# Loading a block's expert register ahead of the row transposes instead of ahead of the up projection

**Profile.** How to read it: one execution, slowest core, us unless ns; L and a number is a source line. 1 busy time by engine, 2 the same in 40 slices (tenths; PEclk the granted TensorE clock), 3 DMA queues, 4 the chain that set the end, 5 groups by cost and what they waited for, 6 DMA issues and landing times.

```text
span 323.5 us, 8333 instructions
## 1 busy us (share of the span) xinstructions
PE 278.2 (86%) x2942; PEld 204.7 (63%) x2942; DVE 215.9 (67%) x581; ACT 179.0 (55%) x388; POOL 117.3 (36%) x168
## 2 busy tenths in 40 slices
PE   4663988999989989989989998689998998988782
PEld 4342756757667767767767765455666666887671
DVE  3503681483796796796796797826788464599985
ACT  1431627657875975876876864655444765431330
POOL 8431151213244153153253686500010000288762
PEclk9895598999999999999999999779999999999998
DMA  7539410069298087099282133121132211123111
GB/s 225 221 69 343 155 25 3 3 161 294 47 282 211 11 288 201 8 284 279 45 238 45 58 112 88 45 80 46 57 97 84 81 64 54 34 59 88 55 48 43
DMA packets 27737, 37.45 MB, mean 116 GB/s; under 512 B 3441, under 2 KB 23345, under 8 KB 27697
## 3 DMA queue, kind: packets, MB, share of 16 engines
q1 hardware_dynamic: 26290, 33.95, 35.4%
q0 software_dynamic: 1152, 2.75, 2.9%
q10 hardware_dynamic: 256, 0.23, 0.3%
HBM read 20.54 MB, written 11.73 MB: 100 GB/s over the span
## 4 chain that ended last, share of the span: by engine, by line
PE 46%; issue 20%; DVE 19%; POOL 9%; ACT 3%; DMA 1%; POOLq 0%; SPq 0%; DVEq 0%; ACTq 0%
DVE mx L1056 6%; PE pa L491 5%; PE ppv L613 4%; PE pu L590 4%; PE ps L626 4%; PE pu L721 3%; PE pa L563 2%; PE pa L540 2%; POOL grouped L1388 2%; PE pa L511 2%; DVE wex_l L1288 2%; PE pa L529 2%; PE pu L768 2%; PE pu L599 2%; PE pd L788 2%
## 5 line engine op out<-in xcount | busy, mean ns | idle before, releaser
L1056 DVE TENSOR_REDUCE mx<-pu 112x1 f32<-112x375 f32 x112 | 56.4, 540 | 8.1 <-PE pu L590 7.9
L884 ACT ACTIVATE pr<-ps 125x448 f32<-125x448 f32 x96 | 47.5, 544 | 10.4 <-PE ps L626 8.0
L590 PE MATMUL pu<-kp,qp 128*112 128x375 f16 x112 | 34.2, 356 | 6.5 <-DVE mx L1056 4.6
L626 PE MATMUL ps<-qp,kp 128*125 128x224 f16 x192 | 32.0, 279 | 2.2 <-ACT pr L884 1.8
L1328 POOL TENSOR_SCALAR kf<-kf 128x512 f32<-128x512 f32 x16 | 16.3, 1020 | 35.3 <-ACT kf L835 34.7
L626 PEld LDWEIGHTS ps<-qp,kp 128*125 128x125 f16 x192 | 20.6, 141 | 11.2 <-ACT pr L884 5.9
L590 PEld LDWEIGHTS pu<-kp,qp 128*112 128x112 f16 x112 | 14.1, 133 | 21.2 <-DVE mx L1056 14.8
L613 PE MATMUL ppv<-pr,vx 125*17 125x112 f32 x768 | 26.9, 272 | 0.0
L1376 POOL TENSOR_TENSOR hd_l<-hd,hd_h 128x224 f16<-128x224 f32 x16 | 10.3, 655 | 42.8 <-ACT hd_h L927 42.6
L1348 POOL TENSOR_TENSOR kc_l<-kc,kc_h 128x750 f16<-128x750 f32 x8 | 12.5, 1558 | 34.9 <-ACT kc_h L828 34.8
L491 PE MATMUL pa<-x_both_in,wqk 128*128 128x112 f32 x128 | 19.0, 312 | 4.4 <-DMA wqk<-in_w_q 4.4
(11 more groups left out here) (218 smaller groups left out, 701.9 us busy)
## 6 DMA issues: line engine op xcount, KB each, us to landing
grouped<-zero SPq DMA_DIRECT2D x9, 768.0 KB, 9.7
wex<-in_w_experts SPq DMA_DIRECT2D x8, 768.0 KB, 6.9
vx<-in_ctx_rows SPq DMA_DIRECT2D x8, 408.0 KB, 3.2
kc<-in_ctx_cols SPq DMA_DIRECT2D x8, 375.0 KB, 8.7
kp<-kc_h SPq DMA_DIRECT2D x64, 46.9 KB, 4.6
xb<-grouped SPq DMA_DIRECT2D x18, 128.0 KB, 2.0
grouped<-ys SPq DMA_DIRECT2D x18, 128.0 KB, 1.7
x_both_in<-in_x_both SPq DMA_DIRECT2D x8, 240.0 KB, 8.6
```

The costliest lines, as they stand in the source:

```text
L590: nc.tensor.matmul(max_banks(b)[h % 2][0:T, 0:S2], qp[:, p, h // 2, h % 2], kp[:, p, h // 2], start=True, stop=True).then_inc(max_mm.sem, 1)
L626: mm = nc.tensor.matmul(psc[u % 2][0:CH, n * 2 * T:(n + 1) * 2 * T], kp[:, p, 2 * q + n, c * CH:(c + 1) * CH], qp[:, p, 2 * q + n].rearran ...
L884: nc.scalar.activation(pr[:, u % NP], psc[u % 2][0:CH, 0:4 * T], ACT.Exp, scale=1.0 / 16.0).then_inc(p_ready.sem, 1)
L1056: nc.vector.tensor_reduce(mx[:, h:h + 1], max_banks(b)[h % 2][0:T, 0:S2], AX_X, ALU.max).then_inc(max_ready.sem, 1)
```

**Old kernel.**

- Median of 3 runs: 325.69 us (324.51 to 326.87)
- The profiled execution: 325.74 us, span 323.5 us
- TensorE matmuls busy: 278.2 us, 86% of the span
- TensorE weight loads busy: 204.7 us, 63%
- VectorE busy: 215.9 us, 67%
- ScalarE busy: 179.0 us, 55%
- Mean granted TensorE clock: 0.949
- Chain that ended last: PE 46%, issue 20%, DVE 19%, POOL 9%

**Task.**

```python
B, T, D = 8, 112, 256          # batch, tokens, width
probs = softmax(einsum('nh,eh->ne', xt, router_w))
scores, expert_idx = top_k(probs, 2)
scores = scores / sum(scores)
h = einsum('nh,ehd->end', xt, up_proj)
hidden = silu(h[..., :256]) * h[..., 256:]
out_e = einsum('end,edh->enh', hidden, down_proj)
out = einsum('ne,enh->nh', gate, out_e)
x = layernorm(x + out)
```

**Patch.** The register load moves from `s_up` to the top of `s_turn_x` of the same block, with the wait for the table of blocks in front of the first. The instruction, its bounds and its 18 executions stay.

```diff
             def s_turn_x(j, p):
+                if j == 0:
+                    pe.wait_ge(table.sem, table.at(0))
+                where_weights[j] = pe.value_load(where[0:1, 1, j:j + 1], min_val=0, max_val=(E - 1) * EW)
                 pe.wait_ge(block_in[j % NX_S], 16 * (j // NX_S + 1))
                 if j == 0:
                     pe.wait_ge(qp_ready.sem, qp_ready.at(B - 1))
...
             def s_up(j, p):
                 if j == 0:
                     pe.wait_ge(low_weights, E)
-                    pe.wait_ge(table.sem, table.at(0))
-                where_weights[j] = pe.value_load(where[0:1, 1, j:j + 1], min_val=0, max_val=(E - 1) * EW)
                 pe.wait_ge(xsl_ready.sem, xsl_ready.at(j))
```

**Effect.** Change in run time: -0.62%.

| | before | after |
|---|---|---|
| Median | 325.54 us (20 runs, 324.18 to 326.97) | 323.96 us (20 runs, 322.42 to 326.67) |
| Ratio to before | | 0.9938, 95% interval 0.9917 to 0.9960 |
| The profiled execution: time, span | 325.74 us, 323.5 us | 324.63 us, 322.4 us |
| First row transpose to the turn of the last block | 213.05 to 274.31 us: 61.26 us | 213.66 to 273.26 us: 59.60 us |
| From there to the end of the span | 49.2 us | 49.1 us |

The kernel is 0.6% faster, 1.6 us of medians. The block stage is 1.66 us shorter; the part behind it is as long as before. The part ahead of it is 0.6 us longer in this pair of executions.

A forecast was written before the change was run, and what follows sets the result against it. The prediction took TensorE to bound the kernel from about 213 to 273 us. It set 3.1 us of new gaps against 3.3 us of old ones and forecast 325.2 us, range 323.3 to 327.2 us.

The forecast's parts named there:

- TensorE bounds the stage: From about 213 to 273 us TensorE limits the kernel, so only the time its matmul array stands empty counts.
- the load is hidden by what is queued ahead of it: The register load occupies TensorE's sequencer, not its array; the array sees only what queued matmuls do not cover.
- a load needs 1.1 us of cover: From the load's start at 214.8 us to the first matmul using it at 215.90 us: about 1.1 us.
- The old gaps: Empty array time ahead of the up projections before the change, summed to about 3.3 us over 18 blocks.
- The new gaps: Empty array time ahead of the 18 transpose pairs after the change, estimated at 3.1 us.
- The first term: 9 x 0.1: about nine transpose pairs behind long covers, which should hide 0.7 us or all of the load.
- The second: 9 x 0.25: the other transpose pairs, behind one or two score or transpose groups, said to leave 0.3 to 0.5 us.
- The number: Forecast time of the whole kernel after the change: 325.2 us; within 1% of before given a chance of 0.84.
- a wash with a slight gain: Overall verdict: 3.1 us of new gaps ahead of the transposes against 3.3 us of old ones ahead of up.
- the wait for the table is no new one: Ahead of the transposes, waiting for the table adds nothing, since a row block is fetched only after the table.
- The strongest way to the slower side: No sequencer lead ahead of the transposes: 0.4 us per gap, 7.2 us in all, about 329.5 us; over 1% slower: 0.08.

**Why the prediction was right in its mechanism and low in its gain.**

A gap is here the distance between the starts of two neighbouring groups of matmuls, less what the first costs when others follow it closely. Main cause of the measured outcome, shown: ahead of the up projections the register load left the matmul array empty for 3.9 us over 18 blocks; ahead of the row transposes the same load leaves it empty for only 2.3 us more than it was there before (2.7 us against 0.4). Ahead of up 0.1 us is left. That is 1.5 us of the 1.66 us by which the block stage shortened (61.26 to 59.60 us). Of the rest, 0.3 us is less waiting ahead of one down projection (0.8 to 0.5 us, since its transposes now come 0.28 us later and shorten a wait for VectorE; with that 0.28 us gone again, the load standing behind six up matmuls, the wait was 0.8 us as before), and against it 0.25 us more stands at another (231.8 to 232.2 us), whose cause is open. The medians moved by 1.6 us, 325.54 to 323.96 us, ratio 0.9938 (0.9917 to 0.9960). Nothing was removed: the load takes its 300 ns, its bound 151 ns and the assertion 18 ns in both kernels. What changed is the cover, the matmul time that is still queued for the array when the load starts.

- That TensorE bounds the stage, so that only gaps of its array count: right. With the load ahead of up made twice the kernel took 333.70 us, 2.35% more than before; a stage with slack would have swallowed 18 further loads of 0.65 us. The gaps ahead of up grew by 7.4 us and the time by 7.9.
- That the load is hidden by what is queued ahead of it and bare otherwise: right. With each load put behind the previous block's six up matmuls, 1.3 us of array time, the gaps that loads had made went, and the time was 322.30 us (ratio 0.9879); with no load at all, every block on one expert's weights, it was 321.55 us (0.9869), the same within the noise. So the load's cost was its uncovered part and, as far as these runs can tell, nothing else.
- That a load needs 1.1 us of cover: read at one place only, the first, whose load took 483 ns instead of 300. At the other 12 places of the kernel before that had a gap, the first up matmul started 0.84 to 0.97 us after the load did, whatever stood between. Ahead of the transposes, in the kernel after, it was 0.75 to 0.91 us at eight of the nine places with a new gap (at the ninth, 217.65 us, with 1.25 us and a gap of 0.09, something else decided). A fixed time less what is queued is just what the prediction's mechanism asks for, so this supports it and corrects the size. That the way to the transposes is about 0.1 us shorter helps the new place; why it is was not tried.
- The old gaps, put at 3.3 us: too low, 3.9 us as counted in the timeline. I had left out part of the short ones, and the one of 0.36 us at 243.80 us, marked as a wait for VectorE.
- The new gaps, put at 9 x 0.1 + 9 x 0.25 = 3.1 us: too high, 2.3 us. The first term, nine places behind a long cover (a down projection, value matmuls, the shift transposes, the logits or another up projection), was right: they have 0.9 us of gaps. The second was the mis-sized one: the nine places behind score and transpose groups have 1.4 us instead of 2.25, since five of them show no new gap at all. (The prediction's own words, 0.3 to 0.5 us at each, would have given 2.7 to 4.5 us, further off still.) Over all 18, eight places have no gap, and in the others it runs from 0.09 to 0.59 us. Where a down projection of six matmuls (0.66 us) stood ahead, it was 0.0 to 0.3 us; the two largest, 0.5 and 0.6 us, stand behind short score groups, as foreseen.
- The number: both sizes erred to the same side, so a forecast gain of 0.2 us became 1.5 us in the gaps, and 325.2 us became 323.96 us. (The sum itself gives 325.5 us; the 0.3 us down to 325.2 have no reason in it.) It still lies in the range, because a range of 3.9 us is wide beside sums of 3 us, and not because the gain was foreseen: "a wash with a slight gain" was half right.
- That the wait for the table is no new one: no run took it apart. In the trace the first transpose group starts 0.54 us behind the score pair ahead of it before the change, and 0.57 us after, so no wait for the table shows there.
- The strongest way to the slower side, 0.4 us bare at each transpose group: did not come. With a load at the transposes and another ahead of up the kernel took 327.84 us (ratio 1.0055, 1.0023 to 1.0086), so loads do cost something at both places; the gaps ahead of the transposes stay the smaller ones, 1.8 us against 5.9.

Why the new place is better is read from the order of steps. Ahead of six of the 18 up projections stood one or two score matmuls of `max` (0.16 us each) and ahead of nine others two transposes (0.22 us); ahead of the transposes stand more often a down projection, a group of value matmuls, the shift transposes, the logits or another up projection. The step just ahead does not settle it alone. Up projections behind two transposes and behind one score matmul had no gap where a down projection stood unbroken ahead of those (229.00 and 246.29 us before the change). And behind 32 value matmuls, 0.9 us, the transposes still waited 0.1 and 0.25 us (220.99 and 268.92 us after): in the kernel's text each four of these matmuls have a wait of their own, so that they are no unbroken group. That these steps, and not some other difference between the two places, set each gap was not tried one by one; that a place behind six up matmuls closes the gaps was.

The Trainium skill, "Perfetto Trace Analysis", section "Sequencer-only Instruction (DRAIN, etc)", says that the profiler reports only the execution of such an instruction, not what comes before and behind it. The trace agrees: the three recorded parts of a load add up to 469 ns, while two loads in a row start 0.64 to 0.67 us apart, and from the start of a load to the first matmul that used it it was 0.84 to 0.97 us at all uncovered places but the first. Whoever sums the recorded parts alone would find little more than half of what the load needs as cover.

**What to carry to other kernels.**

An instruction that only the sequencer executes costs a busy matmul engine nothing if enough matmul time is queued ahead of it and no wait stands between, so move it behind the longest unbroken group of matmuls rather than to the place where its value is needed, or just a step earlier. Here a load needed 0.75 to 0.97 us of cover; 1.3 us of matmuls hid it fully, 0.66 us left 0.0 to 0.3 us bare, and two large gaps, 0.5 and 0.6 us, stood behind score groups of 0.3 to 0.4 us. What counts is what the array still has queued when the load starts, and not the step just ahead: 0.9 us of matmuls with waits among them left up to 0.25 us. Look for it in the idle time ahead of the weight loads that is marked as issue: the array's own rows hide the short gaps.

**What the runs showed of the hardware that was not expected.**

The idle time ahead of the weight loads of the two groups together rose with the time of the kernels: 2.6, 4.6, 7.1, 11.0 and 15.3 us of idle time for medians of 322.3, 324.0, 325.5, 327.8 and 333.7 us. It is a gauge of order and not of size (the last two are 4.3 us apart in idle time and 5.9 us in time), and it holds other waits too: with no load at all it was 2.9 us, 0.6 of them for a DMA, at 321.6 us.

The sequencer can run far ahead. In the kernel with the load behind the up matmuls the first such load started at 216.3 us, before the first of the six matmuls that stand ahead of it had started, at 216.69 us:

```profile
L727 PEldq TENSOR_LOAD <-where x17: 296/302/382, 216.3 to 266.1; - x17
```

```profile
216.69 1.06 PE L722 MATMUL pu<-wex_l,xs_h 128*128 x2
217.55 1.06 PE L722 MATMUL pu<-wex_h,xs_l 128*128 x2
218.40 1.06 PE L722 MATMUL pu<-wex_h,xs_h 128*128 x2
```

The same rows show the clock: 0.85 us from pair to pair is twice the 0.43 us of the other blocks, so the engine was at its lower level, 1.2 GHz. Over 205 to 213 us the granted clock was 0.91 and matmuls were busy for 4.50 of the 8.00 us; over 213 to 218 us it was 0.52. The six matmuls of that one block cost 1.3 us more than in the kernel after, where they ran at 2.4 GHz: nearly as much as the whole change brought, and one reason why single executions of these kernels should not be compared by their total time.
